# A fused attention and spectral-mixing kernel: the first batch projected pair by pair from centred tokens

## The edit

The weights are multiplied by `norm_w` only, straight into `w_c`, and the tokens are centred instead: by VectorE for the first batch, by GpSimd for the others. The weight loads are split, so that those of the first pair and of the keys come first. The first batch is projected a pair at a time (all four tiles, 384 columns) into the four score banks; its squares, sums, inverse norms (the first pair, then the other three together) and normalizations go by pairs. Its values, and all four tiles of the second batch, are projected inside the first iteration, together with the first two tiles of the third. The inverse-norm chain has 13 steps in place of 14. Transposes of the identity are put ahead of the first token transposes and behind them on TensorE.

```diff
--- before.py
+++ after.py
-RN_STEPS = 14
+RN_STEPS = 13
+PAIR_HEADS = HEADS // PAIRS
+PAIR_W = PAIR_HEADS * DH
+WARM = 20
...
     if b == -1:
-        return ([("xT", 0)] + [("pj", t, c) for t in range(T) for c in range(4)] + [("xT", 1)]
-                + [("pj+", t, c) for t in range(2) for c in range(4)] + [("tr", 0, k) for k in range(3)])
+        return [("xT0",)] + [("tr", 0, k) for k in range(3)]
+    if b == 0:
+        return ([("v0", t) for t in range(T)] + [("tr", 1, k) for k in range(3)] + [("xT1",)]
+                + [("pj1", t, c) for t in range(2) for c in range(4)] + [("tr", 2, k) for k in range(3)]
+                + [("pj1", 2, c) for c in range(4)] + [("tr", 3, k) for k in range(3)]
+                + [("pj1", 3, c) for c in range(4)] + [("xT",)] + [("pj", 0, c) for c in range(4)]
+                + [("x1T",), ("mix",)] + [("tr", 0, k) for k in range(3)] + [("pj", 1, c) for c in range(4)])
...
             sp.dma_start(xin[0][:], x_t[0]).then_inc(x_loaded[0], 16)
-            sp.dma_start(nw_col[:], norm_w.rearrange("(d o) -> d o", o=1)).then_inc(s_w, 16)
-            sp.dma_start(w_in[:, QW:QK + KW], wkv).then_inc(s_w, 16)
-            sp.dma_start(w_in[:, 0:QW], wq).then_inc(s_w, 16)
+            sp.dma_start(nw_col[:], norm_w.rearrange("(d o) -> d o", o=1)).then_inc(w_first, 16)
+            sp.dma_start(w_in[:, 0:QW // PAIRS], wq[:, 0:QW // PAIRS]).then_inc(w_first, 16)
+            sp.dma_start(w_in[:, QW:QK], wkv[:, 0:KW]).then_inc(w_first, 16)
+            sp.dma_start(w_in[:, QW // PAIRS:QW], wq[:, QW // PAIRS:QW]).then_inc(w_later, 16)
+            sp.dma_start(w_in[:, QK:QK + KW], wkv[:, KW:2 * KW]).then_inc(w_values, 16)
...
             def token_transpose(m, par):
                 use = token_use(m)
-                wait(pe, x_loaded[par], 8 * m + 16 - 8 * par)
+                wait(pe, x_centered, T * (m + 1))
                 wait(pe, *vacant(*use))
...
+            def first_project(i):
+
+
+                for t in range(T):
+                    wait(pe, first_copied, 2 * i + t // 2 - 1)
+                    mm = pe.matmul(score[t // 2][:, t % 2, 0:PAIR_W], xT[:, t * P:(t + 1) * P],
+                                   w_c[:, i * PAIR_W:(i + 1) * PAIR_W], start=True, stop=True)
+                    if t % 2 == 1:
+                        mm.then_inc(first_written, 1)
+
+            def first_values(t):
+                wait(pe, w_scaled, 5)
+                wait(pe, *vacant(0, "v0", t))
+                pe.matmul(bank_of(0, "v0", t)[:], xT[:, t * P:(t + 1) * P], w_c[:, QK:], start=True, stop=True)\
+                  .then_inc(written(0, "v0", t)[0], 1)
...
+            def warm(n):
+
+
+                for _ in range(n):
+                    pe.transpose(score[1][:, 1, 0:P], ident[:], ident[:])
...
             def transposes(m, i, par):
 
-                if i == 0:
+                if m == 0:
+                    wait(pe, norm_done, i + 1)
+                elif i == 0:
                     wait(pe, norm_done, T * (m + 1))
...
@@ -434,14 +474,22 @@
                     elif post:
                         values(p, 1 - par, UN - 2)
                     else:
+                        first_values(0)
+                        first_values(1)
                         setup_mix()
                     scores(b, i, 0, 2)
                     scores(b, i, 1, 0)
-                    if prep and i == 0:
+                    if b == 0:
+                        if i == 0:
+                            first_values(2)
+                            first_values(3)
+                        else:
+                            project(*((1, 1), (1, 3), (2, 0))[i - 1])
+                    if post and prep and i == 0:
                         project(nb, 2)
                     if post and i == 1:
                         o_transposes(b, p)
-                    if ahead and i >= 2:
+                    if post and ahead and i >= 2:
                         project(b + 2, i - 2)
...
-                    if prep and i == 0:
+                    if b == 0:
+                        if i == 0:
+                            token_transpose(1, 1)
+                        if i < 2:
+                            project(1, 2 * i)
+                        elif i == 2:
+                            token_transpose(2, 0)
+                    if post and prep and i == 0:
                         project(nb, 3)
                     if post and i == 1:
                         out_project(b)
-                    if ahead and i == 1:
+                    if post and ahead and i == 1:
                         token_transpose(b + 2, par)
...
+                    if b == 0 and i == 3:
+                        project(2, 1)
 
             pe.wait_ge(s_const, 6)
+            warm(WARM)
             token_transpose(0, 0)
+            warm(WARM // 2)
+            wait(pe, *copied(*token_use(0)))
+            pe.wait_ge(w_scaled, 2)
+            first_project(0)
+            pe.wait_ge(g_step, 2)
+            pe.transpose(acc[:, 1, 0:UN], g8, ident[0:UN, 0:UN]).then_inc(g_pe, 1)
             pe.wait_ge(max_step, 2)
             pe.transpose(acc[0:1, 0, 0:P], w_top[:], ident[:]).then_inc(max_pe, 1)
             pe.wait_ge(w_scaled, 4)
-            for c in range(4):
-                pe.matmul(score[c // 2][:, c % 2, :], center[:], w_nw[:, c * 512:(c + 1) * 512], start=True, stop=True)\
-                  .then_inc(w_centered, 1)
-            pe.wait_ge(g_step, 2)
-            pe.transpose(acc[:, 1, 0:UN], g8, ident[0:UN, 0:UN]).then_inc(g_pe, 1)
+            first_project(1)
             pe.wait_ge(max_step, 4)
             pe.matmul(acc[:, 0, P:P + 1], ones_row[:], w_guard[:], start=True, stop=True).then_inc(max_pe, 1)
-            pe.wait_ge(w_ready, 4)
-            for t in range(T):
-                project(0, t)
-            token_transpose(1, 1)
-            for t in range(2):
-                project(1, t)
+            first_project(2)
+            first_project(3)
             transposes(0, 0, 0)
             batches(iteration)
...
+            def first_copy(i, half):
+                act.wait_ge(first_written, 2 * i + half + 1)
+                act.copy(qk[0][:, 2 * half:2 * half + 2, i * PAIR_W:(i + 1) * PAIR_W], score[half][:, :, 0:PAIR_W])\
+                   .then_inc(first_copied, 1)
+
+            def first_squares(i):
+
+
+                act.wait_ge(first_copied, 2 * (i + 1))
+                if i == 2:
+                    act.wait_ge(ssq_done, 1)
+                if i == 3:
+                    act.wait_ge(max_step, 2)
+                act.activation(sq0[i].rearrange("p (t n) -> p t n", t=T), qk[0][:, :, i * PAIR_W:(i + 1) * PAIR_W],
+                               ACT.Square).then_inc(sq_done, 1)
...
                     tanh(b, G * i, 1)
+                    if b == 0 and i == 0:
+                        v_copy(0, 0, 0)
+                        v_copy(0, 1, 0)
...
+                    if b == 0 and 1 <= i <= 2:
+                        squares(1, 2 * i - 2, 1)
+                    if b == 1 and i == 0:
+                        squares(2, 1, 0)
+                    if post and prep and i == 1:
                         squares(nb, 3, 1 - par)
                     tanh(b, G * i, 2)
                     tanh(b, G * i + 1, 0)
-                    if prep and i == 0:
+                    if b == 0 and i >= 1:
+                        p_copy(*((1, 1, 1), (1, 3, 1), (2, 0, 0))[i - 1])
+                    if post and prep and i == 0:
                         p_copy(nb, 2, 1 - par)
                     if post and i == 1:
                         o_copy(b)
-                    if ahead and i >= 2:
+                    if post and ahead and i >= 2:
                         p_copy(b + 2, i - 2, par)
                     exp(b, G * i)
-                    if prep and i == 0:
+                    if b == 0:
+                        if i == 0:
+                            v_copy(0, 2, 0)
+                            v_copy(0, 3, 0)
+                        elif i < 3:
+                            squares(1, 2 * i - 1, 1)
...
+                    if b == 0:
+                        if i == 0:
+                            token_copy(1)
+                        if i < 2:
+                            p_copy(1, 2 * i, 1)
+                        elif i == 2:
+                            token_copy(2)
+                    if post and prep and i == 0:
                         p_copy(nb, 3, 1 - par)
                     if post and i == 1:
                         attn_copy(b)
-                    if ahead and i == 1:
+                    if post and ahead and i == 1:
                         token_copy(b + 2)
...
+                    if b == 0 and i == 3:
+                        squares(2, 0, 0)
+                        p_copy(2, 1, 0)
 
             token_copy(0)
-            for c in range(2):
-                act.wait_ge(w_centered, c + 1)
```

(171 more changed lines are left out.)

27 lines of the change are left out of this document (14 added, 13 removed).

## The program it belongs to

```python
x = L0_attn_tokens                               # (8, 512, 128) float32
x = x + layernorm(attn(layernorm(x), norm_w, Wq, Wkv, Wout, q_gamma, k_gamma))
x = x + layernorm(ifft(fft(layernorm(x)) @ w_freq).real + bias)

def attn(tokens, ...):                           # 8 key heads of 64, two query heads to each
    x = rmsnorm(tokens) * norm_w
    q, k, v = x @ Wq, x @ Wk, x @ Wv             # 1024, 512, 512 columns
    q, k = l2norm(q) * (q_gamma + 1) * 8, l2norm(k) * (k_gamma + 1) * 8
    sim = tanh(q @ k.T / 50) * 50 / 8
    out = softmax(where(causal, -max, sim)) @ v
    return out.reshape(n, 512) @ Wout
```

## The kernel as it stood

| | |
|---|---|
| time, median of 2 runs | 732.69 us (731.28 to 734.1) |
| time of the profiled execution | 734.45 us |
| span of its trace | 732.7 us |
| TensorE matmul busy (PE) | 636.9 us, 87% of the span |
| VectorE busy (DVE) | 523.2 us, 71% |
| ScalarE busy (ACT) | 520.2 us, 71% |
| GpSimd busy (POOL) | 233.1 us, 32% |
| chain that ended last, by engine | PE 57%, ACT 25%, DVE 9%, issue 5%, POOL 2%, DMA 1% |
| copies of projected 512-column banks to `qk` (L516, ACT) | 96, mean 586 ns |

### Its profile

How to read it: one execution, slowest core, us unless ns; L and a number is a source line. 1 busy time by engine, 2 the same in 40 slices (tenths; PEclk the granted TensorE clock), 3 DMA queues, 4 the chain that set the end, 5 groups by cost and what they waited for, 6 DMA issues and landing times.

```text
span 732.7 us, 15542 instructions
## 1 busy us (share of the span) xinstructions
PE 636.9 (87%) x6556; PEld 450.1 (61%) x6556; DVE 523.2 (71%) x956; ACT 520.2 (71%) x581; POOL 233.1 (32%) x321
## 2 busy tenths in 40 slices
PE   4849798999899998998899998998899998998862
PEld 1214466667576675767676666667666676676762
DVE  3554697668668878878668778877768779755733
ACT  1727976887868867887868867887868876767510
POOL 1020351134322444154322434154413245313401
PEclk9978998999989999999989999999989999999966
DMA  4000010000000100010000100010000100010010
GB/s 133 0 15 1 1 30 2 1 2 15 1 2 1 30 15 2 1 30 16 2 1 1 30 1 2 1 30 1 2 1 1 30 2 1 2 31 1 2 30 15
DMA packets 14432, 8.94 MB, mean 12 GB/s; under 512 B 657, under 2 KB 14106, under 8 KB 14362
## 3 DMA queue, kind: packets, MB, share of 16 engines
q1 hardware_dynamic: 14362, 7.94, 3.9%
HBM read 5.84 MB, written 2.10 MB: 11 GB/s over the span
## 4 chain that ended last, share of the span: by engine, by line
PE 57%; ACT 25%; DVE 9%; issue 5%; POOL 2%; DMA 1%; SPq 0%; POOLq 0%; ACTq 0%; DVEq 0%
PE bank L296 15%; PE score L323 13%; ACT prob L589 8%; PE acc L355 8%; ACT prob L582 8%; PE acc L348 5%; PE acc L350 5%; ACT sq L569 5%; PE bank L375 4%; PE bank L307 4%; DVE p_lo L884 2%; ACT kT L538 2%; DVE p_hi L882 2%; PE bank L364 1%; POOL prob L719 1%
## 5 line engine op out<-in xcount | busy, mean ns | idle before, releaser
L719 POOL TENSOR_SCALAR_AFFINE_SELECT prob<-prob 128x256 f32<-128x256 f32 (+1 forms) x192 | 92.2, 510 | 408.5 <-ACT prob L589 408.5
L582 ACT ACTIVATE prob<-score 128x768 f32<-128x768 f32 (+1 forms) x192 | 161.4, 881 | 68.6 <-PE score L323 66.2
L323 PE MATMUL score<-qT,kT 64*128 64x512 f32 (+3 forms) x1024 | 171.1, 463 | 3.7 <-issue 2.3
L589 ACT ACTIVATE prob<-prob,exp_bias 128x2560 f32<-128x2560 f32 x64 | 155.2, 2426 | 0.0
L348 PE MATMUL acc<-vs,p_hi 128*128 128x65 f16 x896 | 132.7, 196 | 25.4 <-DVE og L895 17.8
L355 PE MATMUL acc<-vs,prob 128*128 128x65 f32 x768 | 139.8, 293 | 0.0
L296 PE MATMUL bank<-w_c,xT 128*128 128x512 f32 x256 | 126.5, 638 | 14.5 <-ACT vf L528 7.2
L884 DVE TENSOR_TENSOR p_lo<-prob,p_hi 128x1792 f16<-128x1792 f32 x64 | 131.6, 2057 | 2.2
L882 DVE CAST p_hi<-prob 128x1792 f16<-128x1792 f32 x64 | 78.4, 1225 | 76.5 <-POOL prob L719 76.5
L350 PE MATMUL acc<-vs,p_hi 128*128 128x64 f16 x896 | 132.3, 197 | 0.0
L350 PE MATMUL acc<-vs,p_lo 128*128 128x64 f16 x896 | 132.0, 196 | 0.0
(11 more groups left out here) (111 smaller groups left out, 773.3 us busy)
## 6 DMA issues: line engine op xcount, KB each, us to landing
xin<-in_L_attn_tokens_dram SPq DMA_DIRECT2D x8, 256.0 KB, 2.9
xres<-in_L_attn_tokens_dram SPq DMA_DIRECT2D x8, 256.0 KB, 3.1
out_dram<-res SPq DMA_DIRECT2D x8, 256.0 KB, 2.4
prob<-in_L_attn_Wkv_dram SPq DMA_DIRECT2D x1, 512.0 KB, 4.9
prob<-in_L_attn_Wq_dram SPq DMA_DIRECT2D x1, 512.0 KB, 5.8
w_out<-in_L_attn_Wout_dram SPq DMA_DIRECT2D x1, 256.0 KB
late<-dft_dram SPq DMA_DIRECT2D x1, 192.0 KB
late<-n_L_ffn_w_freq_real_dram SPq DMA_DIRECT2D x1, 64.0 KB
```

The lines of the kernel that those rows point to most:

```text
L323: mm = pe.matmul(s[:, h, at:at + N - j * P], kT[i % 2][rows, j * P:(j + 1) * P], qT[i % 2][rows, g, j * P:N], start=True, stop=True)
L582: act.activation(prob[q % 3][:, at:at + 2 * w].rearrange("p (g n) -> p g n", g=2), score[(UNITS * k + u) % 2][:, :, 0:w], ACT.Tanh).then_i ...
L589: act.activation(prob[q % 3][:], prob[q % 3][:], ACT.Exp, bias=exp_bias[:, 0:1], scale=SOFTCLAMP * DH ** -0.5).then_inc(exp_done, 1)
L719: gp.affine_select(out=blk, in_=blk, compare_op=ALU.is_ge, fill=0.0, base=0, pattern=[[0, 2], [0, 2], [1, P]] if n == 1 else [[0, 2], [1, P]],
```

## On the chip

New time over old: 0.9752, so faster.

| | before | after |
|---|---|---|
| time, median | 732.82 us (10 runs, 731.28 to 739.75) | 716.68 us (11 runs, 712.14 to 720.36) |
| time of the profiled execution | 734.45 us | 713.58 us |
| span of its trace | 732.7 us | 711.9 us |
| TensorE busy, and idle (span less busy) | 636.9 us, 95.8 us | 633.6 us, 78.3 us |
| first scores of the first batch | 63.0 us | 22.2 us |

The ratio of the times is 0.9752, with a 95% interval of 0.9715 to 0.9789: faster by 2.5%, some 18 us (the two medians alone differ by 16.1 us). Experiments are compared by such ratios, since each ran beside the kernel before on its own chip; spans and marks are those of one profiled execution of each kernel. Of the last experiment's kernel only the times are used, since its profiled execution was a disturbed one.

A forecast was written before the change was run, and what follows sets the result against it. Until 63 us engines wait for each other, then TensorE sets the pace. With the second iteration 23 us sooner and 1 us lost later, 732.7 - 23 + 1 gives about 710 us, range 703 to 719.

The forecast's parts named there:

- 1 us later on: Later iterations: sums moved into the second iteration cost under 1 us, entered in the total as +1.
- By pairs only one round stands ahead of the first scores: Start: one round of project, copy, square, sum, normalize; first scores at about 24 us, 39 us sooner.
- 12 us of work and 4 us of stalls in the shared banks: First iteration on TensorE: moved projections and transposes add 12 us, bank stalls 4 us; second iteration at about 115 us.
- Later iterations stay as they are: After the first iteration: unchanged but for centring on GpSimd, off the path, and moved sums, under 1 us.

The follow-up runs named there:

- the last experiment: Kernel before with early statistics, plus identity transposes around the first token transposes and centring matmuls ahead of the maxima's transpose; ratio 0.9827, 723.3 us.

## Looking back

### Why the prediction was right, and where it was not

The prediction was 710 us, within 703 to 719, and faster; measured were 716.7 us, and faster. The sum was: first scores 39 us sooner, 16 us given back in the first iteration, 1 us later on, 22 us in all. The profiled spans differ by 20.8 us: 40.9 us sooner, 20.8 us given back, and 0.8 us gained later. That the total came so close is in part luck: the first iteration took back 4.8 us more than forecast, and the start and the later iterations together gave 3.7 us more. The ratio of the times, 0.9752 (0.9715 to 0.9789), is 18 us.

**What the gain is.** TensorE idles 17.5 us less over the span (95.8 to 78.3 us), and its busy time is almost the same (636.9 and 633.6 us). But 5.8 us of the busy time after are the transposes of the identity, which compute nothing. Counted as waiting, they leave 11.7 of the 20.8 us as waits that are gone and 9.1 us as work that is gone; the largest piece of that work that was looked at is the four centring matmuls, 5.2 us before.

**The main cause.** The largest single piece is a step that the prediction did not see. The statistics of the second batch's tokens on VectorE moved from behind the first batch's last normalization to the middle of its sums. Before, GpSimd waited 32.1 us for them, ScalarE's copy of the second batch's values waited 7.6 us for GpSimd, and TensorE 7.2 us for the bank that this copy frees. The kernel before with this one step moved, and nothing else, took 0.9848 of its time (0.9778 to 0.9918): some 11 of the 18 us, 6 to 16 by the interval. From there to the kernel after in steps, each on top of the last: with TensorE's start changed as well the ratio was 0.9827 (0.9759 to 0.9894); with projecting, squaring and summing by pairs, the centred tokens, the split loads and the shorter chain 0.9847 (0.9779 to 0.9916); with the squares, sums and inverse norms of half the second batch moved into the first iteration 0.9812 (0.9749 to 0.9874); and with the uncentred weights, the moved projections and the first pair's own chain, which is the whole change, 0.9752. At each of these later steps the intervals of the two neighbours overlap. In another order the shares could be others.

**"By pairs only one round stands ahead of the first scores": right in the time, and only in part the reason.** The first scores were put at 24 us, because one round of project, copy, square, sum and normalize would stand ahead of them, and they came at 22.2 us. But first scores that come early are not all time gained. With one chain of inverse norms for all four pairs, and the rest as in the change, the first scores came 10.8 us later and the second batch 7.8 us later, and the ratio was 0.98 (0.9765 to 0.9836), some 3.5 us more, with overlapping intervals. With projecting, squaring and summing by pairs, the early statistics and the changed start kept, and the other parts that were tried undone, the first scores came at 46.1 us, 10 us sooner than in the kernel before with the early statistics alone (56.5 us); the ratios were 0.9847 and 0.9848. There the first iteration gave back what the start gained: it was some 9 us longer (83.0 and 73.7 us), 4.7 us of it because about as many matmul records ran at a granted clock of 0.90 in place of 0.98, and the rest in idle time (12.3 and 7.8 us), where its longest wait, 5.3 us, is for VectorE's last normalization of the second batch. The named parts overlap too: undone one at a time, the moved projections, the uncentred weights and the first pair's own chain left ratios of 0.9789, 0.9784 and 0.98, and undone all three together 0.9812 (0.9749 to 0.9874). Between that and 0.9752 lie some 4 us, at the edge of what was measured; by the traces the second batch starts 8.3 us later without the three (126.6 and 118.3 us).

**"12 us of work and 4 us of stalls in the shared banks": the step that failed.** The prediction had the first iteration grow by 12 us of TensorE work and by 4 us of stalls in the two banks that the small products share. The amount of work was right, but it took 14.6 us, because the first iteration ran at a granted clock of 0.89 and not 0.95; in a kernel with the weights centred again, where it ran at 0.95, it held 12.1 us more than before (79.5 and 67.4 us). The stalls were 6.2 us and not in the banks: TensorE waited 5.2 us for a small copy of products of the spectral mix, which stands behind long steps in VectorE's queue, and 3.3 us for VectorE's last normalization of the second batch. A kernel with both waits taken away by reordering idled for 8.6 us in its first iteration in place of 14.1 (7.9 before), had its second batch start at 106.5 us in place of 118.3 and took 0.9621 of the time of the kernel before (0.9591 to 0.9652), some 10 us less than the change; the spans differ by 5.1 us, since its later iterations ran at a lower clock. The prediction put VectorE's added work at 9 us, and did not ask where it stands in the program. It came to 17.6 us (53.7 to 71.3 us): the sums, the chain and the normalizations of the first batch's other three pairs had moved behind the first scores too, and the copy stood behind most of them. The Trainium skill's page "TensorE: Matmul & The Clock Gate" states, in its passage on engine queue depths, that VectorE's queue is strictly first in, first out; this trace agrees: the copy waits from the product's end at 26.8 us to 36.6 us behind VectorE's queue.

**"Later iterations stay as they are": right**, 594.4 and 593.6 us. The centring on GpSimd and the shorter chain make no difference there that can be seen.

**What stays open.** With the second batch's projections moved into the first iteration, the wait for the statistics might be gone, in part at least, without moving these; the changed kernel with late statistics was not run, so the 11 us are what the early statistics give alone, not their share within the change. The split weight loads, the shorter chain and the transposes of the identity were not tried alone.

### What to carry to other kernels

When the start of a pipelined kernel is long, follow each wait back through the engines that do little: here GpSimd, 32% busy, stood idle for 32 us for a 1.2 us step that VectorE had at the wrong place, and moving one line gave some 11 us (6 to 16). Do not count a start as gained because the first product comes earlier; look at when the second iteration starts, and at the clock that the stretch up to there was granted. And where work moves into an iteration, check for each engine which small result now stands behind the long steps in its queue.

### What the hardware showed that was not expected

The granted clock gave back a part of what was saved. In the kernel before, equal iterations alternate between two lengths with it, 83.4, 80.3, 83.4, 80.2 and 83.4 us in a row. Two of them (window; length; busy PE, PEld, DVE, ACT, POOL with instructions; granted clock; DMA share; GB/s):

```profile
232.80:313.10 80.30, 74.98 (x820) 53.44 (x818) 63.81 (x117) 64.65 (x74) 30.03 (x38) 1.00 0.04 11
313.10:396.50 83.40, 78.07 (x820) 55.73 (x817) 64.18 (x117) 64.54 (x74) 30.02 (x38) 0.96 0.04 11
```

The same 820 records take 3.1 us more at 0.96. In the kernel with TensorE's two waits for VectorE taken away, the first iteration ran at 1.00 in place of 0.89, and the stretch behind it at 0.94 in place of 0.96; over the span its TensorE was busy for 633.9 us at a mean of 0.951, and the changed kernel's for 633.6 us at 0.951. The times of the changed kernel fall into two groups in the same way: 712.1 to 713.6 us at a mean granted clock of 0.951 to 0.961, and 716.7 to 720.4 us at 0.940 to 0.949. The profiled execution (713.6 us) is of the first group, and that of the kernel before lies 1.6 us over its median, which is why the spans show a larger gain than the medians, 20.8 and 16.1 us.

At the very start the granted clock does not tell the rate. In the kernel after, the timeline of TensorE shows 20 transposes of the identity and then ten more of the same:

```profile
2.50 4.53 PE L332 MATMUL score<-ident 128*128 128x128 f32 x20 [2.50 <-POOLq L782]
...
7.37 1.25 PE L332 MATMUL score<-ident 128*128 128x128 f32 x10
```

That is 227 ns each, and then 125, while the clock column reads 1.00 from 0 to 22 us. The Trainium skill's page "TensorE: Matmul & The Clock Gate" states, in Part 1, that an idle array runs at 1.2 GHz by default and that activity releases the 2.4 GHz; the two rates agree with that, the column does not. In a kernel with the weights centred again behind these transposes, the eight records of the centring took 3.7 us, and 5.2 us in the kernel before, which has none ahead.

Two of VectorE's small steps stretched to the length of GpSimd's. The timeline of the kernel after, in the stretch that TensorE waits for:

```profile
27.21 1.12 POOL L820 TENSOR_TENSOR vs<-vf,vs 128x512 f16<-128x512 f32 x1
27.25 1.14 DVE L991 TENSOR_SCALAR ssh<-ssg 128x72 f32<-128x72 f32 x1
...
28.97 1.12 POOL L820 TENSOR_TENSOR vs<-vf,vs 128x512 f16<-128x512 f32 x1
28.98 1.17 DVE L993 TENSOR_SCALAR rn<-bits 128x72 int32<-128x72 int32 x1
```

A step of 72 elements takes 1.14 us beside GpSimd's 1.12 us; the same step of 48 elements in a stretch without GpSimd takes 0.19 us. If the three steps there (1.14, 0.52 and 1.17 us) had taken 0.23 us, as the next steps of 72 elements in this chain did, the chain would have been some 2.1 us shorter, by this estimate. The Trainium skill's page "SBUF — State Buffer", section "Who interferes with whom", states that VectorE in its two-port modes and GpSimd hold a shared port in turn, for a whole instruction; the equal lengths agree with it, but no run shows in which mode these steps ran, and none took the port away.
